# The passage from graph layer to experts reordered: totals behind the ranks of batch 15, a semaphore for each parity of the fills, slots of batches 14 and 15 ahead of zt_l

### What is the reference?

```python
def reference(x, adj, ...):                      # x: 16 x 512 x 256, adj: 512 x 512
    # graph layer
    mi = einsum('bkd,od->bko', layernorm(x), W[:, :Din])
    mj = einsum('bkd,od->bko', layernorm(x), W[:, Din:])
    a = adj.astype(x.dtype); deg = a.sum(axis=1)
    x = x + deg[None, :, None] * (mi + b) + einsum('ij,bjo->bio', a, mj)
    # feed-forward layer of 8 experts, one for each token
    xf = layernorm(x).reshape(-1, 256)
    idx = argmax(xf @ Wg + bg, axis=-1)
    for e in range(8):
        h = relu(xf @ W1[e] + b1[e])             # 256 -> 512
        y = h @ W2[e] + b2[e]                    # 512 -> 256
        out = where((idx == e)[:, None], y, out)
    return x + out
```

### Which lines change?

The order of instructions changes on all engines in the passage. TensorE: all aggregation tiles of batch 15, then the transposes of tile 0, then the ranks of batch 14; the ranks of batch 15 and the totals come behind the whole second layer of tile 0; the transposes of tile 3 (EARLY) come ahead of the last chunk of the second layer of tile 2, and no longer in all_experts. VectorE: two additions of batch 15 ahead of the choice for batch 14; all hidden parts of tile 0 ahead of the choice for batch 15; make_table behind the hidden parts of tile 1; the low part of tile 3 behind two quarters of the weights of expert 1, and ahead of finishing tile 2. ScalarE: normalise(1) ahead of hidden(0, 0). GpSimd: the first scatter of batch 13 ahead of add_mi(15, 1). The fills behind the experts are counted on two semaphores, one for even and one for odd experts, and two are issued ahead. The outputs of tiles 0 and 2 go to buffers of their own (y_even, tok_even).

```diff
@@ -168,8 +168,10 @@
         hl_ = sb("hl_", [P, KH, TILE], F32R)
         res = sb("res", [P, TH, D])
         y = sb("y", [P, TH, D])
+        y_even = sb("y_even", [P, TH, D])
         tok_early = sb("tok_early", [P, TH], I32)
         tok = sb("tok", [P, TH], I32)
+        tok_even = sb("tok_even", [P, TH], I32)
         ew_h0 = sb("ew_h0", [P, W1N + W2N], F32R)
         ew_l0 = sb("ew_l0", [P, W1N + W2N], F32R)
 
@@ -250,7 +252,8 @@
         s_table = sem("table_steps")
         TABLE = 5
         s_base = sem("tiles_in_words_steps")
-        s_fill = sem("filling_stored")
+        s_empty = sem("empty_block_stored")
+        s_fill = [sem(f"filling_stored{i}") for i in range(2)]
 
         s_raw = [sem(f"expert_weights_loaded{i}") for i in range(2)]
         s_ewh, s_ewl = sem("expert_weights_high"), sem("expert_weights_low")
@@ -266,6 +269,7 @@
         s_yp = sem("output_products")
         s_y = sem("y_written")
         s_out = sem("output_scattered")
+        s_out_first = sem("output_of_first_tile_scattered")
 
         s_passed = sem("waits_passed")
 
@@ -348,7 +352,7 @@
             load_x(1)
             load_x(2)
             sp.wait_ge(s_const, CONSTS)
-            sp.dma_start(rows[EMPTY:EMPTY + TILE, :].rearrange("(t p) n -> p t n", p=P), filling[:]).then_inc(s_fill, 16)
+            sp.dma_start(rows[EMPTY:EMPTY + TILE, :].rearrange("(t p) n -> p t n", p=P), filling[:]).then_inc(s_empty, 16)
             for b in range(2, B):
                 load_x_transposed(b)
                 if b + 1 < B:
@@ -371,7 +375,7 @@
 
                 end = sp.value_load(table_i[0:1, 0, bass.ds(e, 1)], min_val=0, max_val=E * CAP - TILE)
                 sp.dma_start(rows[bass.ds(end, TILE), :].rearrange("(t p) n -> p t n", p=P),
-                             filling[:]).then_inc(s_fill, 16)
+                             filling[:]).then_inc(s_fill[e % 2], 16)
 
             def early_row(g):
 
@@ -389,7 +393,7 @@
             sp.wait_ge(s_sc[0], scattered(B - 4))
             sp.wait_ge(s_sc[1], scattered(B - 5))
             sp.wait_ge(s_early_row, EARLY - 1)
-            sp.wait_ge(s_fill, 16)
+            sp.wait_ge(s_empty, 16)
             for g in range(EARLY - 1):
                 load_tile(g, early_row(g))
             sp.wait_ge(s_sc[1], scattered(B - 3))
@@ -400,27 +404,29 @@
 
             sp.wait_ge(s_table, 1)
             fill_behind(0)
+            fill_behind(1)
             sp.wait_ge(s_table, TABLE)
             base = EARLY
             for e in range(E):
                 if e % WORD == 0:
                     counts = tiles_of(sp, e // WORD)
                 tiles = counts[e % WORD]
-                sp.wait_ge(s_fill, 16 * (e + 2))
+                sp.wait_ge(s_fill[e % 2], 16 * (e // 2 + 1))
                 for parity in range(2):
                     sp.wait_ge(s_sc[parity], 16 * NT * B // 2)
                 first_row = sp.value_load(table_i[0:1, 3, e:e + 1], min_val=0, max_val=(E - 1) * CAP + EARLY * TILE)
                 with sp.Fori(0, tiles) as n:
                     load_tile(base + n, sp.snap((first_row + n * TILE).with_bounds(min_val=0, max_val=E * CAP - TILE)))
-                if e < E - 1:
-                    fill_behind(e + 1)
+                if e < E - 2:
+                    fill_behind(e + 2)
                 base = behind(sp, base, tiles)
 
             for n in range(2):
                 load_tile(base + n, 0)
             sp.wait_ge(s_rt, 16 * (base + 3))
             hold(sp)
-            sp.wait_ge(s_out, 16 * TH * (base + 1))
+            sp.wait_ge(s_out_first, 16 * TH)
+            sp.wait_ge(s_out, 16 * TH * base)
             hold(sp)
 
 
@@ -554,31 +560,30 @@
                         if s < B:
                             proj_j(s, t)
                             proj_i(s, t)
-                        if t == 2 and 2 <= s < B or t == NT - 1 and s == B:
+                        if t == 2 and 2 <= s < B:
                             ranks(s - 2)
-                        if t == NT - 1 and s == B:
-                            transpose_rows(0)
-                        if s <= B:
-                            agg(s - 1, t, parts)
+                        agg(s - 1, t, parts)
+                transpose_rows(0)
+                ranks(B - 2)
                 pe.wait_ge(s_xg, NT * B)
                 pe.wait_ge(s_mjl, NT * B)
                 pe.wait_ge(s_ewl, QUARTERS)
                 first_layer(0, 0)
                 pe.wait_ge(s_x1, NT * B)
-                second_layer(0, 0, range(1))
+                second_layer(0, 0, range(KH - 1))
+                transpose_rows(1)
+                second_layer(0, 0, range(KH - 1, KH))
                 ranks(B - 1)
-                second_layer(0, 0, range(1, 2))
                 pe.wait_ge(s_seen, 2 * B)
                 pe.wait_ge(s_slot, 2 * B - 1)
                 pe.matmul(total_ps, ones_b[:], seen[B % 2][:], start=True, stop=True).then_inc(s_total, 1)
-                second_layer(0, 0, range(2, KH - 1))
-                transpose_rows(1)
-                second_layer(0, 0, range(KH - 1, KH))
                 first_layer(1, 0)
                 transpose_rows(2)
                 second_layer(1, 0)
                 first_layer(2, 0)
-                second_layer(2, 0)
+                second_layer(2, 0, range(KH - 1))
+                transpose_rows(EARLY)
+                second_layer(2, 0, range(KH - 1, KH))
 
             def transpose_rows(g):
 
@@ -621,7 +626,6 @@
             def all_experts():
                 pe.wait_ge(s_table, TABLE)
                 counts = [tiles for n in range(E // WORD) for tiles in tiles_of(pe, n)]
-                transpose_rows(EARLY)
                 base = EARLY
                 for e in range(E):
                     pe.wait_ge(s_ewl, QUARTERS * e + QUARTERS // 2)
@@ -772,8 +776,8 @@
                 split_quarter(1, 1, k, None)
             normalise(0)
             copy_transposed(0)
+            normalise(1)
             hidden(0, 0)
-            normalise(1)
             copy_transposed(1)
             normalise(2)
             hidden(1, 0)
@@ -988,13 +992,14 @@
                 dve.wait_ge(s_tok, g + 1)
                 dve.tensor_copy(tok_early[:].unsqueeze(2), rt[:, g % RING, :, D:D + 1].bitcast(I32)).then_inc(s_free, 1)
 
-            def finish_tile(g):
-                dve.wait_ge(s_out, 16 * TH * (g + 1))
+            def finish_tile(g, stored, count, values=y, tokens=tok):
+
+                dve.wait_ge(stored, 16 * TH * count)
                 dve.wait_ge(s_free, 2 * (g + 1 + RING))
-                dve.tensor_copy(tok[:], tok_early[:]).then_inc(s_tok, 1)
+                dve.tensor_copy(tokens[:], tok_early[:]).then_inc(s_tok, 1)
                 for t in range(TH):
                     dve.wait_ge(s_yp, TH * g + t + 1)
-                    dve.tensor_tensor(y[:, t, :], y_ps[t], res[:, t, :], ALU.add).then_inc(s_y, 1)
+                    dve.tensor_tensor(values[:, t, :], y_ps[t], res[:, t, :], ALU.add).then_inc(s_y, 1)
 
             def take_early(g):
 
@@ -1075,45 +1080,43 @@
 
             dve.sem_inc(s_y, TH)
             add_x1(B - 1, 0)
+            add_x1(B - 1, 1)
+            statistics2(B - 1, 0)
             choose(B - 2)
             count_chosen(B - 2)
             shift2(B - 2)
-            add_x1(B - 1, 1)
-            statistics2(B - 1, 0)
+            find_slots(B - 2)
+            low_transposed(0)
             add_x1(B - 1, 2)
             count_done(B - 2)
-            find_slots(B - 2)
-            low_transposed(0)
             add_x1(B - 1, 3)
             statistics2(B - 1, 1)
             variance2(B - 1)
             add_done()
-            hidden_parts(0, range(1))
+            hidden_parts(0, range(KH))
             choose(B - 1)
             count_chosen(B - 1)
             shift2(B - 1)
-            hidden_parts(0, range(1, HALF_H))
             find_slots(B - 1)
-            hidden_parts(0, range(HALF_H, KH))
+            low_transposed(1)
             region_ends()
-            low_transposed(1)
             dve.wait_ge(s_b2, 32)
             residual(0)
-            finish_tile(0)
-            make_table()
+            finish_tile(0, s_out, 1, y_even, tok_even)
             hidden_parts(1, range(KH))
             low_transposed(2)
+            make_table()
             residual(1)
-            dve.wait_ge(s_pi, NT * B)
-            split_quarter(1, 1, 0)
-            finish_tile(1)
+            finish_tile(1, s_out, 1)
             hidden_parts(2, range(KH))
             residual(2)
-            split_quarter(1, 1, 1)
-            finish_tile(2)
+            dve.wait_ge(s_pi, NT * B)
+            for k in range(HALF_H):
+                split_quarter(1, 1, k)
+            low_transposed(3)
+            finish_tile(2, s_out_first, 1, y_even, tok_even)
             for k in range(HALF_H, QUARTERS):
                 split_quarter(1, 1, k)
-            low_transposed(3)
             dve.wait_ge(s_table, TABLE)
             base = EARLY
```

(23 more changed lines are left out.)

### What does the profiler show before the change?

One profiled execution on the slowest core, in us unless ns is written; L12 is line 12 of the kernel. 1 busy time (PEld: TensorE's weight loads), 2 busy tenths in 40 slices (PEclk: granted clock), 3 DMA queues, 4 the chain that ended last, 5 costly groups with the idle time before them and its releaser, 6 DMA issues.

```text
span 421.8 us, 11713 instructions
## 1 busy us (share of the span) xinstructions
PE 404.5 (96%) x3381; PEld 395.5 (94%) x3381; DVE 327.0 (78%) x870; ACT 252.3 (60%) x604; POOL 290.7 (69%) x316
## 2 busy tenths in 40 slices
PE   8999999999999999988999999999999999999990
PEld 5899999999999999978899999999999999999990
DVE  5979888888888888877857778689677877786660
ACT  5854444444445555346477787667677776776660
POOL 5465888888888888867446766666666656666562
PEclk9999999999999999999999999999999999999997
DMA  7625774444444441137446554453253523221110
GB/s 262 228 102 200 251 251 151 152 152 151 152 152 152 150 152 53 51 103 241 134 119 203 151 181 138 110 194 95 88 192 100 173 69 121 85 88 37 48 53 3
DMA packets 40486, 57.86 MB, mean 137 GB/s; under 512 B 4734, under 2 KB 29182, under 8 KB 40448
## 3 DMA queue, kind: packets, MB, share of 16 engines
q1 hardware_dynamic: 29536, 35.22, 26.7%
q0 software_dynamic: 6624, 16.92, 11.2%
q10 hardware_dynamic: 4288, 5.25, 3.8%
HBM read 38.07 MB, written 20.62 MB: 139 GB/s over the span
## 4 chain that ended last, share of the span: by engine, by line
PE 39%; POOL 24%; issue 17%; DMA 10%; DVE 4%; POOLq 2%; SPq 2%; ACT 1%; DVEq 0%; ACTq 0%
PE ao_ps L610 15%; POOL expert_rows L1224 10%; POOL x L1216 8%; PE pj_ps L599 7%; DMA rt<-expert_rows 7%; PE pi_ps L599 7%; POOL rs L1197 3%; PE pi_ps L504 2%; PE zt_ps L589 2%; PE pj_ps L504 2%; DMA out<-y,tok 2%; PE ao_ps L525 2%; PE zt_ps L432 1%; DMA expert_rows<-filling 1%; POOL out L1175 1%
## 5 line engine op out<-in xcount | busy, mean ns | idle before, releaser
L1175 POOL DMA_INDIRECT out<-y,tok x72 | 75.5, 1049 | 68.0 <-DVE y L997 55.8
L1224 POOL DMA_INDIRECT expert_rows<-x,slot_i x64 | 68.7, 1074 | 18.4 <-issue 16.6
L980 DVE TENSOR_TENSOR hl_<-hr,hh 128x256 fp32r<-128x256 f32 x144 | 60.5, 426 | 18.3 <-ACT hh L768 12.1
L674 ACT ACTIVATE mj_h<-pj_ps,rs 128x264 fp32r<-128x264 f32 x64 | 30.8, 482 | 66.0 <-PE pj_ps L504 63.5
L765 ACT ACTIVATE hr<-pj_ps,b_t 128x256 f32<-128x256 f32 x72 | 34.2, 475 | 56.2 <-PE pj_ps L599 56.1
L525 PE MATMUL ao_ps<-mj_h,adj_h 128*128 128x264 f32 x256 | 64.9, 284 | 0.0
L525 PE MATMUL ao_ps<-mj_l,adj_h 128*128 128x264 f32 x256 | 64.9, 284 | 0.0
L1281 POOL TENSOR_TENSOR res<-rt,b_sb 128x512 f32<-128x512 f32 x33 | 42.8, 1298 | 13.4 <-DVE hl_ L980 8.8
L1216 POOL TENSOR_TENSOR x<-xin,mi 128x528 f32<-128x528 f32 x32 | 43.0, 1344 | 9.3 <-ACT xin L685 9.0
L525 PEld LDWEIGHTS ao_ps<-mj_h,adj_h 128*128 128x128 f32 x256 | 48.3, 189 | 0.0
L525 PEld LDWEIGHTS ao_ps<-mj_l,adj_h 128*128 128x128 f32 x256 | 48.2, 188 | 0.0
(11 more groups left out here) (186 smaller groups left out, 1344.6 us busy)
## 6 DMA issues: line engine op xcount, KB each, us to landing
rt<-expert_rows SPq DMA_DIRECT2D x38, 260.0 KB
xt<-x_t SPq DMA_DIRECT2D x16, 512.0 KB, 5.5
xin<-x SPq DMA_DIRECT2D x16, 512.0 KB, 4.0
stage<-L_ffn_W ACTq DMA_DIRECT2D x10, 512.0 KB, 4.3
stage<-L_ffn_W SPq DMA_DIRECT2D x6, 512.0 KB, 5.6
expert_rows<-filling SPq DMA_DIRECT2D x9, 260.0 KB, 2.6
out<-y,tok POOLq DMA_INDIRECT x72
stage<-adj_t SPq DMA_DIRECT2D x2, 512.0 KB, 7.0
```

The costliest lines, as they stand in the source:

```text
L674: act.activation(mj_h[b % 2][:, t, :], pj_ps[t % 2][:, 0:GX], ACT.Identity, scale=rs1[b % 2][:, t:t + 1]).then_inc(s_mjh, 1)
L980: dve.tensor_tensor(hl_[:, c, :], hr[:, c, :], hh[:, c, :].bitcast(F32), ALU.subtract).then_inc(s_hl, 1)
L1175: pool.indirect_dma_start(out=out_rows, out_offset=bass.IndirectOffsetOnAxis(ap=tokens.bitcast(U32), axis=0), in_=values, in_offset=None, ...
L1224: pool.indirect_dma_start(out=rows, out_offset=bass.IndirectOffsetOnAxis(ap=slot_i[b % 2][:, t:t + 1].bitcast(U32), axis=0), in_=x1[b % X1 ...
```

### How fast was the old version?

| | |
|---|---|
| time, median of 3 runs | 424.25 us (423.19 to 428.97) |
| time of the profiled execution | 423.59 us |
| its span | 421.8 us |
| mean granted TensorE clock | 0.993 |
| TensorE busy | 404.5 us (96%) |
| VectorE busy | 327.0 us (78%) |
| GpSimd busy | 290.7 us (69%) |
| ScalarE busy | 252.3 us (60%) |
| TensorE busy from 180 to 195 us | 11.90 of 15 us |
| TensorE busy from 195 to 205 us | 10.00 of 10 us |
| TensorE busy from 205 to 215 us | 8.07 of 10 us |

### What happened to the run time?

Run time went up by 0.54%.

The kernel before took 424.29 us (median of 20 executions), the changed one 427.12 us (20 executions): a ratio of 1.0054, 95% interval 1.0032 to 1.0075. It is slower, by 0.5%, and the forecast was 421.5 us. The profiled execution of the changed kernel has a span of 425.3 us, 3.5 us more than before.

What follows compares the result with a forecast made beforehand. TensorE, busy almost throughout, was taken to bound the kernel, so only idle time could be won: 2.3 us from tile 3's earlier first layer plus 0.4 us from scatters, 2.7 of 5 us idle, giving 421.5 us (419.8 to 424.0).

Steps and rivals of the forecast that it cites:

- only TensorE's idle time can be won: Whole kernel: TensorE is busy almost throughout and sets the end; the passage holds about 5 us idle.
- The waits in the passage: TensorE, 180 to 215 us: waits for zt_l, the choice for batches 14 and 15, and zt_h, together 4.4 us, each targeted.
- The wait for the totals of batch 15: TensorE, after the second layer of tile 0: a new wait of about 1.5 us, as totals follow ranks at once.
- The floor set by the scatters: Last scatter issued at 198.97 us, tile 3's load leaving at 203.35 us, bound TensorE; scatters may end 0.4 us earlier.
- its strongest way to the other side: Later choice of batch 15 and table delay last scatters and tile 3's load by 3 to 4 us; time near 425.5 us.
- the first layer of tile 3 runs freely from about 208.7 us: TensorE, after tile 3's load, normalising, transposes, zt_h and zt_l: that layer runs freely from about 208.7 instead of 211 us.
- The fills: Two fills ahead take the 2.66 us store from between the loads of tiles 3 and 4; tile 4 leaves 2.4 us earlier.

### Why was the prediction wrong?

It forecast 421.5 us, 2.7 us less than before, and the kernel takes 427.12 us, 2.8 us more.

**The main cause: the new buffers moved the experts' weights against the activations, and the expert layer ran 2.4% slower with TensorE busy throughout.** The step of the prediction that failed is its first, that only TensorE's idle time can be won: it kept the pace of the matmuls fixed and had no term for it. It dealt with y_even and tok_even as code and never as bytes in front of other tiles. Before, a tile of 256 rows took 6.01 us, in the changed kernel 6.15 us, at full clock and without a wait. Two runs show the cause from both sides. With 32 unused bytes ahead of the weights and nothing else changed, the kernel before took 428.57 us against 425.20 beside it (ratio 1.0109, interval 1.0070 to 1.0148). With y_even and tok_even allocated behind all other tiles, the changed kernel took 425.05 us against 425.67 (ratio 0.9984, interval 0.9948 to 1.0020), where it had stood at 1.0054 (1.0032 to 1.0075). The difference of the two ratios of the changed kernel, 0.7% or 3 us, is the price of the placement. Why the placement sets the pace stays open.

Over the 32 tiles from tile 4 on, the trace gives 3.2 us (196.85 for 193.64), though 32 times 0.145 us would be 4.6. The other 1.4 us the kernel before loses in another way. In its trace one tile, at 281 us, takes 0.76 us more than the others, behind a wait of VectorE for an output scatter to land, and several take up to 0.2 us more. From 216 to 420 us VectorE waits 6.2 us in all for such scatters before, and 2.9 us in the changed kernel. Over all eight kernels traced it is 6.2 to 9.2 us in the four at the faster pace and 0.6 to 4.3 us in the four at the slower one.

**The waits in the passage: right in what goes, wrong in what it is worth.** The prediction wanted to take away the waits for the choices of batches 14 and 15, for zt_l and for zt_h. These four sum to 4.4 us before and to 0.4 us (zt_h) after. The wait for the totals of batch 15, forecast at about 1.5 us, is 0.4. But one wait of 2.3 us, for zn of tile 3, takes their place.

**The floor set by the scatters: the right bound, mis-sized with the wrong sign.** The prediction let the last scatter of rows, and with it the load of tile 3, come 0.4 us earlier. It was issued 1.2 us later (200.18 for 198.97 us). VectorE now finishes all hidden parts of tile 0 before it chooses for batch 15, so the slots come 1.2 us later (194.74 for 193.50 us), GpSimd idles 1.0 us for them, and two of its scatters take 1.3 and 1.1 us instead of 1.0. The load of tile 3 leaves at 204.61 instead of 203.35 us. The prediction named just this as its strongest way to the other side, but at 3 to 4 us; it was 1.3 us, and with the 0.4 us forecast the other way it took 1.7 us from a forecast gain of 2.7. The 425.5 us named for that case lie nearer to the measured time, but by another cause.

**The step "the first layer of tile 3 runs freely from about 208.7 us": late by 1.7 us.** Of these, 1.3 us are the later load. The rest is the way from the load to the layer, which took 5.8 us where the prediction had 5.4 (from 203.35 to 208.7 us). TensorE waits 2.3 us in one piece and starts that layer at 210.42 us. Then the clock falls to half from 210.7 to 214.1 us, which costs 1.5 us (16 matmuls at 0.213 us instead of 0.118) and had no term in the sum. The Trainium skill, in "TensorE: Matmul & The Clock Gate" (Part 1, the HAM clock gate), says that inactivity brings the engine from 2.4 to 1.2 GHz; the trace agrees in kind, with two matmuls 0.43 us apart in this time and 0.24 us apart behind it, after the idle time of 2.3 us. With the weights moved by another 32 bytes the changed kernel kept the slower pace and the half clock; with the transposes of tile 3 put back behind the last chunk on top of that, the gap broke into pieces of 1.7 and 0.9 us and the clock stayed full (mean granted clocks of 0.989 to 0.994 in six executions, against 0.980 to 0.991 in eight). Still the time stayed (426.54 for 426.63 us). Nor is a half clock a mark of the new order alone: the mean granted clock of single executions of the kernel before runs from 0.984 to 0.993, and the kernel before with activations and weights moved by 32 bytes showed it from 188.0 to 191.4 us in its profile. The 1.5 us are those of the profiled execution.

**The fills: right in kind, worth less.** The prediction counted on two fills issued ahead to let the load of tile 4 leave 2.4 us earlier. The store of 2.66 us left the chain between the loads of tiles 3 and 4, but the load of tile 4 left only 0.9 us earlier (208.04 for 208.92 us), since it also waits for the load of tile 3 to land, 3.0 us after 204.61. TensorE never waited for tile 4.

All this together is the new order, and with the placement of before it measures a ratio of 0.9984. In the trace of the changed kernel with the two buffers last, the transposes of tile 4 start 32.41 us after the second aggregation tile of batch 15, against 32.67 before: 0.3 us won, of 2.7 forecast.

The Trainium skill, in "TensorE: Matmul & The Clock Gate" (Part 2, step 1, LDWEIGHTS), says of TensorE's two read ports: "Loading the next tile's weights doesn't steal SBUF read bandwidth from the running matmul." Here the relative start of the two operands changes the pace by 2.4%, with all loads of weights overlapped in both cases (PEld, the weight loads, is busy for 50.00 us of 50 from 288 to 338 us, before as after). So the measurement decides that placement can cost, whatever its mechanism; that the two reads collide is not shown. By the Trainium skill's "SBUF — State Buffer" (Operand start alignment), an fp32 operand may start at any multiple of 4 bytes. By that rule the layouts of all eight kernels are legal, and the traces show that they differ by 0.15 us a tile.

### What carries over to other kernels?

A new buffer is a change to every tile allocated behind it. Allocate additions last, or compare the starts of the operands of the busiest matmuls before and after, and test the layout alone, with an unused pad and no other change, before crediting or blaming a new order. A meter that shows it at once: the number of matmuls in a stretch where TensorE is fully busy at full clock.

Before counting idle time ahead of a wait as gain, ask what ends that wait. Here a chain of GpSimd's scatters and a load did, and moving TensorE's work ahead only gathered its idle time into one piece of 2.3 us, behind which the clock fell to half.

### What did the runs show of the hardware?

- Matmuls of 128x256 in fp32r whose operands are the same in shape, type and order ran at two paces, 434 or 435 and 425 to 427 from 288 to 338 us, by where the weights start against the activations: fast at distances of 20544 and 22720 bytes (64 past a multiple of 128), slow at 20576 and 22624 (96 past) and 22656 (0 past). 32 past was not tried. That both operands start at the same place within 64 bytes is not enough: at 22656 they do. The first layer of an expert is touched more: two of its matmuls take 0.237 us instead of 0.229 in the mean, two of the second layer 0.239 instead of 0.235.
- At half clock the difference is gone: the matmuls are 0.213 us apart in the changed kernel (96 past a multiple of 128) as in the same kernel with the two buffers allocated last (64 past).
- The graph layer's matmuls (264 and 272 columns) kept their pace in sum when their stationary operands adj_h and xt_hi moved by 2080 bytes, but not one by one: of six that build one tile of pi, the first was followed by the next after 121.9 ns before and 126.6 after, the second after 126.7 and 122.7 (means from 40 to 178 us). Their moving operands lie 1056 or 1088 bytes apart, so that each layout has several distances within 128 bytes; that the gains and losses cancel for this reason is argued, not tested. With 32 bytes in place of the 2080, the same 126.5 and 122.8 ns came out: 2 KB more or less made no difference.
- The layout alone doesn't fix the pace. At a distance of 22720 bytes it alternates, 5.92 and 6.09 us, two tiles of each, and from 371 us on every tile takes 6.10 us without a wait. This stays open.
- Executions at the fast pace scatter more (422.2 to 429.0 us over 20 of the kernel before, 425.1 to 428.2 over 20 of the changed kernel): with more of its schedule near the landing of the output scatters, TensorE meets waits of 0.3 to 1.9 us at places that change from one execution to another. That this is the reason is argued from the eight traces and was not tested.
